# Adaptive conditioning, attention and an 8-bit feed-forward on eight cores: the loads, the start, the Hadamard stages and the instruction order rewritten

**Profiler page.** The page is one execution under the profiler, slowest core; times in us unless marked ns, Lnnn a source line. Parts: engine busy times, 40 slices in busy tenths (PEclk is TensorE's granted clock), DMA queues, the critical chain, the costliest instruction groups (busy, mean ns, idle before and its releaser), DMA issues.

```text
span 134.8 us, 3250 instructions; the slowest of 8 cores (128.0 to 134.8 us)
## 1 busy us (share of the span) xinstructions
PE 120.7 (90%) x1363; PEld 95.4 (71%) x1363; DVE 88.9 (66%) x173; ACT 74.5 (55%) x123; POOL 46.4 (34%) x46
## 2 busy tenths in 40 slices
PE   6906999999999999999999999769898969879981
PEld 2305579999999988888786797669686566637450
DVE  1116403303996563976778798895989999976872
ACT  4023333544949996985899465645942933373020
POOL 3750900000695799443837940394000000000000
PEclk9997555799999999999999999986999999999999
DMA  2798999995000047700000000000000020010102
GB/s 77 159 251 188 268 294 325 335 339 191 6 0 15 0 133 245 261 1 0 7 0 0 15 5 0 0 5 0 0 5 0 0 83 0 2 78 34 44 5 78
DMA packets 5790, 11.62 MB, mean 86 GB/s; under 512 B 656, under 2 KB 1040, under 8 KB 5776
## 3 DMA queue, kind: packets, MB, share of 16 engines
q1 hardware_dynamic: 4944, 10.10, 24.2%
q10 hardware_dynamic: 544, 1.05, 2.7%
q0 software_dynamic: 288, 0.26, 0.7%
HBM read 10.36 MB, written 1.05 MB: 85 GB/s over the span
## 4 chain that ended last, share of the span: by engine, by line
PE 70%; DVE 15%; issue 6%; DMA 3%; ACT 3%; SPq 1%; DVEq 0%
PE bank L403 34%; PE bank L546 6%; PE bank L530 5%; PE bank L360 4%; PE bank L379 4%; PE bank L509 4%; DMA cst_sb<-cst 3%; DVE hid L1080 3%; PE bank L451 3%; PE bank L396 3%; PE bank L460 2%; DVE u L1069 2%; ACT hid_upper L800 2%; PE bank L477 2%; PE bank L592 1%
## 5 line engine op out<-in xcount | busy, mean ns | idle before, releaser
L360 PE MATMUL bank<-up_w 128*128 128x512 bf16 x47 | 11.6, 380 | 0.0
L1311 POOL TENSOR_TENSOR wv_lo<-v_kd,wv_hi 128x1024 fp32r<-128x1024 f32 x2 | 4.7, 2390 | 18.2 <-ACT wv_hi L711 18.2
L403 PE MATMUL bank<-h_hi,wk_hi 128*128 128x256 f32 x32 | 10.5, 328 | 0.0
L1324 POOL TENSOR_TENSOR s<-s,srow 128x512 f32<-128x512 f32 x8 | 8.4, 1051 | 5.4 <-DVE srow L1012 5.4
L732 ACT ACTIVATE k_bd<-bank,slot_mask 128x256 f32<-128x256 f32 x16 | 6.6, 474 | 6.5 <-PE bank L403 6.4
L403 PE MATMUL bank<-h_lo,wk_hi 128*128 128x256 f32 x32 | 10.2, 319 | 0.0
L403 PE MATMUL bank<-h_hi,wk_lo 128*128 128x256 f32 x32 | 10.2, 318 | 0.0
L1296 POOL DMA_INDIRECT w_in<-w,row_idx x8 | 9.3, 1157 | 1.7 <-issue 1.5
L360 PE MATMUL bank<-y 128*128 128x512 bf16 x24 | 8.6, 533 | 1.2 <-DVE y L1146 1.2
L530 PE MATMUL bank<-q1T,up_w 128*128 128x128 bf16 x128 | 8.7, 229 | 1.1 <-DVE q1T L1061 1.1
L281 POOL TENSOR_TENSOR gT<-gT 128x256 f32<-128x256 f32 x12 | 8.5, 730 | 2.6 <-ACT gT L770 2.3
(11 more groups left out here) (135 smaller groups left out, 347.6 us busy)
## 6 DMA issues: line engine op xcount, KB each, us to landing
x_in<-x SPq DMA_DIRECT2D x4, 256.0 KB, 5.0
k_bd<-wkT ACTq DMA_DIRECT2D x2, 512.0 KB, 6.1
s<-wqT SPq DMA_DIRECT2D x1, 1024.0 KB
v_kd<-wvT SPq DMA_DIRECT2D x1, 1024.0 KB, 10.6
late<-upT SPq DMA_DIRECT2D x1, 1024.0 KB, 13.7
hid<-upT SPq DMA_DIRECT2D x1, 1024.0 KB, 16.6
late<-downT SPq DMA_DIRECT2D x1, 1024.0 KB, 5.7
hid<-downT SPq DMA_DIRECT2D x1, 1024.0 KB, 6.1
```

The source lines that it names most:

```text
L360: pe.matmul(dst, bf[:, 0:P], bf[:, 0:512], start=True, stop=True)
L403: mm = pe.matmul(dst, lhs(a, k), rhs(b, k), start=(k == 0 and n == 0), stop=(k == KC - 1 and n == 2))
L1324: pool.tensor_tensor(s[:, c % 2, heads(r), :], s[:, c % 2, heads(r), :], srow[:, 2, heads(r)].unsqueeze(2).broadcast_to([P, 8, T]), ALU.mu ...
```

**Old kernel.**

| | us |
|---|---|
| median of 3 runs | 136.0 |
| lowest, highest | 134.64, 136.99 |
| span of the profiled execution, slowest core (core 5) | 134.8 |
| spans of the 8 cores | 128.0 to 134.8 |
| busy on that core: TensorE, VectorE, ScalarE, GpSimd | 120.7, 88.9, 74.5, 46.4 |

**Task.**

```
# x: (64, 64, 512), batch b, channel c, feature t; setup scales the conditioning bias by 7.04
w = w1[subjects]; b = bias[subjects]              # one of 8 64x64 matrices and bias rows per batch
h = einsum('bct,bcd->bdt', x, w) + b[:, :, None]
q, k, v = h @ Wq.T, h @ Wk.T, h @ Wv.T            # 512x512 each, 16 heads of 32
a = softmax(q k^T / sqrt(32) + alibi, causal) v   # 64 tokens per batch
x = x + a @ Wo.T
g = einsum('bct,bcd->bdt', x, w2[conditions])     # one of 200 64x64 matrices per batch
# hbitlinear(x, w): Walsh-Hadamard transform of x over features, rows quantized to 8 bits by their
# absolute maximum; w quantized to -1, 0, 1 by its mean absolute value; then the product
u = square(relu(hbitlinear(g, w_up)))             # 1024 features, never negative
x = x + hbitlinear(u, w_down)
```

**Modification.**

- The indirect loads of w1 for tiles 0 and 1 and of the bias are gone. All 8 matrices of w1 (256 KB to both partition halves together) and the bias table come by plain DMA, and VectorE picks a batch's entry: a product with a one-hot mask, and a sum. The bias is added by one matmul over 40 partitions (high parts and low parts) for each half, instead of two.
- wk and wq are laid out and loaded in quarters by output columns, split in quarters, and the products take a quarter of wk and one of wq in turn.
- The ALiBi table is made on chip by one GpSimd product instead of a 512 KB load.
- Rounding: ScalarE writes int8, and VectorE clips that, for the two ternary weights (one clip for two passes before) and for both activations.
- The second transform's row maximum is read from entry 0: its input is never negative, so entry 0 is the plain sum and the largest. The maximum's pass, the pass that combined the last stage on VectorE and the copy `hid_upper` ahead of it are gone.
- For tiles 0 to 2 the stage of nearest blocks is done on GpSimd ahead of the matmuls (two operations of 128x512); tile 3 has it within the matmuls, 16 of 512 columns in place of 16 of 256.
- Small scales of one column move from VectorE to GpSimd (`unit1`, `back2`).
- The unused matmuls in the middle and at the end are taken out; 16 and 6 stay at the start (18 and 6 before). All engines' orders are rewritten; up_w's load follows the splits of wk and wq, as it uses their buffers.

```diff
...
+        bias_sel = u_hi[0:BIAS_ROWS, :, 0:T]
+        bias_parts = u_hi[0:BIAS_ROWS, 0, T:2 * T]
+        ones_b = u_lo[0:BIAS_ROWS, 0, :]
+        w1_table = u[:, 0:KC].rearrange("p a b -> p (a b)").rearrange("p (n d) -> p n d", n=N_SUB)
+        w1_masked = u[:, KC:FC].rearrange("p a b -> p (a b)").rearrange("p (n d) -> p n d", n=N_SUB)
+        w_int = u_near[:, :, :].rearrange("p a b -> p (a b)").bitcast(I8).rearrange("p (h n) -> p h n", h=2)
+        idle = q2_int[:, :].bitcast(BF16)
...
+            sp.dma_start(pack_sb[:, :], pack).then_inc(s_pack, 16)
+            for e in range(2):
+                sp.dma_start(w1_table[e * T:e * T + T], w1.rearrange("s c d -> c s d")).then_inc(s_table, 16)
+            load_x(0)
+            load_x(1)
+            for m in range(KC):
+                load_quarter("wk", wkT, m)
+                load_quarter("wq", wqT, m)
+            load_x(2)
+            load_x(3)
+            sp.dma_start(flat(v_kd).rearrange("p (k n) -> p k n", k=KC), wvT.rearrange("(k p) n -> p k n", p=P)).then_inc(s_wv, 16)
+            sp.wait_ge(d_wklo, KC)
+            load_ffn_weight(0, 0)
+            sp.wait_ge(p_wqlo, KC)
+            load_ffn_weight(0, 1)
+            for t, k0, k1 in WO_STAGES:
+                sp.dma_start(flat(t)[:, 0:(k1 - k0) * D].rearrange("p (k n) -> p k n", k=k1 - k0),
+                             woT.rearrange("(k p) n -> p k n", p=P)[:, k0:k1, :]).then_inc(s_wo, 16)
             for half in range(2):
-                load_ffn_weight(sp, 0, half)
-            load_w(sp, "wo", woT)
-            for half in range(2):
-                sp.wait_ge(d_fclip, half + 1)
-                load_ffn_weight(sp, 1, half)
+                sp.wait_ge(a_fround, half + 1)
+                load_ffn_weight(1, half)
...
+            def fill_idle(n):
+                pe.wait_ge(d_zero, 1)
                 for _ in range(n):
-                    pe.matmul(dst, bf[:, 0:P], bf[:, 0:512], start=True, stop=True)
-            def fill_p(c, n):
-                pe.wait_ge(d_olo, c + 1)
-                keep_clock(n, up_w[:, 0, :], bank[6])
+                    pe.matmul(bank[2], idle[:, 0:P], idle[:, 0:512], start=True, stop=True)
...
                 for e in range(2):
-                    for diag in bias_diag:
-                        pe.matmul(h_out(c)[:, e], ones_b[:, :], diag[:, 2 * c + e, :].unsqueeze(1).broadcast_to([B, KC, T]),
-                                  start=(diag is bias_diag[0]), stop=False)
+                    pe.matmul(h_out(c)[:, e], ones_b, bias_sel[:, 2 * c + e, :].unsqueeze(1).broadcast_to([BIAS_ROWS, KC, T]),
+                              start=True, stop=False)
...
+                if c < 2:
+                    pe.wait_ge(d_pick, c + 1)
+                else:
+                    pe.wait_ge(s_w1[c], 16)
...
+                group, name, m = j // JOBS, ("wk", "wq")[j % 2], j % JOBS // 2
...
+            def hadamard2(f, far):
                 if f == 0:
                     pe.wait_ge(d_had, 2)
-                pe.wait_ge(d_ulo, 2 * f + half + 1)
-                for apart in range(2):
-                    dst = bank[4 + apart][:, half * 2 * P:(half + 1) * 2 * P]
-                    for odd in range(2):
-                        for piece in (u_hi, u_lo):
-                            mm = pe.matmul(dst, piece[:, 4 * half + 2 * apart + odd, :], neighbour_signs[odd],
-                                           start=(odd == 0 and piece is u_hi), stop=(odd == 1 and piece is u_lo))
+                pe.wait_ge(d_ulo, 2 * f + far + 1)
+                dst = bank[ffn_banks[f][far]]
+                if f < LAST:
+                    for near in range(2):
+                        cols = dst.rearrange("p (m c n) -> p c m n", m=2, c=2)[:, near]
+                        for middle in range(2):
+                            for piece in (u_hi, u_lo):
+                                mm = pe.matmul(cols, piece[:, 4 * far + 2 * middle + near, :], middle_signs[middle],
+                                               start=(middle == 0 and piece is u_hi), stop=(middle == 1 and piece is u_lo))
+                else:
+                    for middle in range(2):
+                        for near in range(2):
+                            for piece in (u_hi, u_lo):
+                                mm = pe.matmul(dst, piece[:, 4 * far + 2 * middle + near, :], both_signs[middle, near],
+                                               start=(middle + near == 0 and piece is u_hi), stop=(middle + near == 2 and piece is u_lo))
                 mm.then_inc(s_f2, 1)
...
-            pe.wait_ge(d_zero, 1)
-            kept = y1[:, :].bitcast(BF16)
-            keep_clock(18, kept, bank[0])
+            fill_idle(16)
             add_bias(0)
             add_bias(1)
             cond1(0)
             cond1(1)
-            keep_clock(6, kept, bank[2])
+            fill_idle(6)
             add_bias(2)
             add_bias(3)
...
-            hadamard2(3, 0)
-            hadamard2(3, 1)
-            keep_clock(21, up_w[:, 0, :], bank[6])
+            last_turn_q2(0)
             last_turn_q2(1)
-            last_turn_q2(0)
-            fill_c(3, 2)
-            last_down()
+            down_last()
...
+            def scale_y2(f, half):
+                act.wait_ge(s_f2, 2 * f + half + 1)
+                act.wait_ge(d_scale2, f + 1)
                 if f >= 1:
-                    act.wait_ge(d_hid, 2 * f)
-                act.activation(hid_upper[:, :], bank[5], ACT.Copy).then_inc(a_upper, 1)
-            def scale_y2(f):
-                act.wait_ge(d_scale2, f + 1)
-                cols = slice(0, FF // 2 if f == LAST else FF)
-                act.activation(hid[:, f % 2, cols], hid[:, f % 2, cols], ACT.Copy, bias=MAGIC, scale=sc2[:, f % 2, 4:5]).then_inc(a_y2, 1)
+                    act.wait_ge(d_q2, 2 * f + half - 1)
+                act.activation(q2_int[:, half_ff(half)], bank[ffn_banks[f][half]], ACT.Copy, scale=sc2[:, f % 2, 5:6]).then_inc(a_y2, 1)
...
+                act.activation(w_int[:, half, :], stage[half][:, :], ACT.Copy, scale=wsum[:, n, 4:5]).then_inc(a_fround, 1)
...
+            def pick_w1(c):
+                dve.wait_ge(s_table, 32)
+                dve.wait_ge(d_own, 1)
+                if c >= 1:
+                    dve.wait_ge(d_pick, c)
+                dve.tensor_tensor(w1_masked, w1_table, own_subject[:, c, :].unsqueeze(2).broadcast_to([P, N_SUB, T]), ALU.mult).then_inc(d_masked, 1)
+                dve.wait_ge(d_masked, c + 1)
+                dve.tensor_reduce(w1_in[:, c, :], w1_masked.rearrange("p n d -> p d n"), AX.X, ALU.add).then_inc(d_pick, 1)
+            def select_bias():
+                dve.wait_ge(s_bias, 16)
+                dve.wait_ge(d_bzero, 1)
+                dve.tensor_copy(bias_parts[0:N_SUB, :], bias_raw[:, :]).then_inc(d_bias, 1)
+                dve.wait_ge(d_bias, 1)
+                dve.tensor_tensor(bias_parts[LO_ROWS, :], bias_raw[:, :], bias_parts[0:N_SUB, :].bitcast(F32), ALU.subtract).then_inc(d_bias, 1)
+                dve.wait_ge(d_bias, 2)
+                dve.wait_ge(d_ownb, 1)
+                dve.tensor_tensor(bias_sel, bias_parts.bitcast(F32).unsqueeze(1).broadcast_to([BIAS_ROWS, B, T]),
+                                  own_batch[:, :].unsqueeze(2).broadcast_to([BIAS_ROWS, B, T]), ALU.mult).then_inc(d_bsel, 1)
...
-            def clip_low(n, half):
+            def clip(n, half):
                 dve.wait_ge(a_fround, 2 * n + half + 1)
-                dve.tensor_scalar(ffn_half(n, half), ffn_stage(half), MAGIC, -1.0, ALU.subtract, ALU.max).then_inc(d_fclip, 1)
-            def clip_high(n, half):
-                dve.wait_ge(d_fclip, 2 * n + half + 1)
-                dve.tensor_scalar(ffn_half(n, half), ffn_half(n, half), 1.0, None, ALU.min).then_inc(d_fready, 1)
+                dve.tensor_scalar(ffn_half(n, half), w_int[:, half, :], 1.0, -1.0, ALU.min, ALU.max).then_inc(d_fready, 1)
...
-            def last_stage(f, n):
-                dve.wait_ge(a_upper, f + 1)
-                by_pairs = "p (far n) -> p far n"
-                dve.tensor_tensor(hid[:, f % 2, :].rearrange("p (far two n) -> p far two n", far=2, two=2)[:, :, n],
-                                  bank[4].rearrange(by_pairs, far=2), hid_upper[:, :].rearrange(by_pairs, far=2),
-                                  (ALU.add, ALU.subtract)[n]).then_inc(d_hid, 1)
-            def max2(f):
-                dve.wait_ge(d_hid, 2 * f + 2)
-                dve.tensor_reduce(sc2[:, f % 2, 0:1], hid[:, f % 2, :], AX.X, ALU.max, apply_absolute_value=True).then_inc(d_max2, 1)
...
             def scale2(f):
-                dve.wait_ge(d_fold1, f + 1)
-                dve.wait_ge(d_max2, f + 1)
-                dve.tensor_scalar(sc2[:, f % 2, 2:3], sc2[:, f % 2, 0:1], sc2[:, f % 2, 1:2], EPS, ALU.mult, ALU.max).then_inc(d_lim2, 1)
+                dve.wait_ge(s_f2, 2 * f + 1)
+                dve.wait_ge(p_floor, f + 1)
+                if f >= 2:
```

(93 more changed lines are left out.)

772 lines of the change are left out of this document (374 added, 398 removed).

**Predicted.** Bounds: TensorE's bias wait and half clock at the start, TensorE's chain to 80 us, then TensorE, ScalarE and a busy VectorE. 136.0 - 9 - 2 - 5 - 3 gave 117, stated as 118 us for ScalarE; 8 in 10 between 112 and 125.

**Effect.** The edit saved 5.6% of the run time.

| | before | after |
|---|---|---|
| median, us (6 runs each) | 136.17 | 128.12 |
| lowest, highest | 134.64, 137.79 | 127.48, 130.15 |
| ratio, 95% interval | | 0.944 [0.937, 0.952] |
| spans of the 8 cores, profiled execution | 128.0 to 134.8 | 120.7 to 126.4 |

The change made the kernel faster by 5.6%, or 8.05 us. Forecast were 118 us, 112 to 125: the direction was right, the size was not.

What follows compares the result with a forecast made beforehand.

Steps and rivals of the forecast that it cites:

- The start: 9 us forecast: Start of the kernel: first q or k product from 19.51 to near 12 us, gain 7.5, plus up to 2.5 from the clock.
- the half-clock stretch: Start: TensorE at a granted clock of 0.50 until 23.5 us; losing part of it was worth up to 2.5 us.
- 2 us for unused matmuls: Middle: unused matmuls on the chain of waits, taken out, are worth about 2 us.
- The way to a slower kernel that the forecast named: After 80 us: gaps drop the clock to 0.50, GpSimd's stage delays tiles; 140 us; slower by over 2% given 0.03.
- VectorE: 16 us less forecast: VectorE loses last-stage passes 5.2 us, the maximum's 4.9, one up_w clip 2.7 and small operations, mostly after 80 us.
- 5 and 3 us forecast: 5 us from VectorE's lighter load, mostly after 80 us; 3 us at the end from the earlier scale and overlapped rounding.
- The 5 us for VectorE's lighter load: Middle: some 16 us off VectorE, partly the limit after 80 us, with latency given back to GpSimd; counted as 5.
- The latency that GpSimd's nearest stage costs: Middle: GpSimd's nearest stage gives back latency for tiles 0 to 2; no separate size given.
- a scale from the first half overlaps with the second: End: scale follows the first half of a transform, rounding overlaps with its second half; 3 us less.
- The 19 us of the forecast: Whole kernel: the terms 9, 2, 5 and 3 us taken from 136.0, giving 117 us, stated as 118.

**Why the prediction missed its range.**

**What made the kernel faster.** The time fell from 136.17 to 128.12 us. The main cause is that the second scale comes from entry 0 of the row, ready after half a transform, in an order built on it: with the maximum computed again the whole gain was gone. Neither of the two does it alone: in the old order a scale from entry 0 gave 0.7 us, within noise, and in the new order with the maximum computed again the time was 139.4 us, no faster than before (ratio 1.011), and the feed-forward part, from the first tile's up-projection to the last matmul, took 58.8 us instead of 47.4. With two VectorE passes of the same length put in but the early scale kept, the part took 51.4 us and the kernel 132.3. The second cause is the earlier start: the first attention product came at 14.3 us instead of 18.4 on the median core, and with w1 gathered again for the first two tiles it came at 18.0 and the time was 130.5. How much of the start is the bias's, which the old kernel waited for until 11 us, was not measured. On the median core the start gained 4.1 us, the attention part lost 1.5 and the feed-forward part gained 4.2 (52.7 to 47.4 us, of which 1.1 is a transform that moved out of it). The loads in quarters, the ALiBi table made on chip and the int8 clips were not tested apart.

**The start: 9 us forecast, 4.1 measured.** The forecast had the first product at 12 us and the half-clock stretch mostly gone. First, the w1 table's 256 KB landed at 7.3 us, and a pick took 0.70 us for the product and 1.02 for the sum over strided entries, where I had 0.69 for each; then come the conditioned tile, copies and the split, so that even the cores at full clock began at 13.5 to 13.9. Secondly, TensorE still idled while the table landed and the picks ran, 7.4 to 9.2 us and 9.9 to 11.1 us on the slowest core, and behind that four of the eight cores fell to a granted clock of 0.50 for 3.4 to 6.8 us. The slowest core did the second group of six unused matmuls in 2.46 us, one at full clock 1.24 for five. Thirdly, holding the clock gave little of it back: with both gaps filled by unused matmuls no core fell before 19.5 us, and the kernel took 127.6 us at the median, 125.4 at the lowest, against 128.1. Then it was loads: the slowest core waited 1.8 us for x of tile 2, and with x moved ahead of half the weights the time stayed at 127.8, the waits going to quarters of wq and wk and to the down-projection's weight. I had counted no price for loads that come earlier all at once, on a kernel that moves 11.33 MB on each core. The Trainium skill, in "TensorE: Matmul & The Clock Gate", Part 1, says that the number of matmuls at the lower clock at a kernel's start varies from run to run. The fall here comes at about 11 us, behind idle time and not at the first matmul, and it too varies: 4 of 8 cores of one execution are on either side.

**The middle: 2 us for unused matmuls, and nothing was left of it.** Through the attention part the lead did not grow but shrank, from 4.1 us to 1.5 (1.1 of that because a transform of tile 1 was moved into it). The step that failed is taking a filler's length on the chain as its price. TensorE's order waits for the softmax and for copies whether or not it is filled: between the first scores and the first up-projection 2.4 us of fillers went, and TensorE's idle time rose from 0.5 to 1.7 us on the median core. In the kernel before, taking all fillers behind the start out gave 138.4 us instead of 136.2 (ratio 0.991 to 1.035), with a granted clock of 0.81 or 0.82 on all eight cores from the last tile's up-projection on, where it had been 1.00. The way to a slower kernel that the forecast named, gaps that lower the clock, was thus real in the old order, but small. In the changed kernel that stretch stayed at 1.00 without fillers, as TensorE is nearly full there (0.7 us idle of 15.2).

**VectorE: 16 us less forecast, 7.0 measured.** It was busy 88.9 us before and 81.9 after. The passes that the forecast took off (the transform's last stage, the maximum, one clip of up_w) are gone. But the picks cost 3.4 us, and instructions that read SBUF while GpSimd works became longer: the split of a quarter of wk took 0.68 us alone and up to 1.37 beside GpSimd's own subtraction, `gT`'s two-input passes went from 420 to 758 ns and the clip of `q` from 406 to 829. GpSimd's busy time rose from 46.4 to 65.1 us, so these overlaps are what the change made. For `gT` and `q` a run shows it: without GpSimd's nearest stage both took 422 ns again. That GpSimd is the cause for the split of wk too is read from the overlap. The Trainium skill, in "GPSIMD Engine Reference", Specifications, has GpSimd share its SBUF interfaces with VectorE, with contention for VectorE instructions of two SBUF inputs or in a 2-port perf mode; the longer splits of wk, which have two SBUF inputs, agree with it.

**The feed-forward part and the end: 5 and 3 us forecast, 4.2 together measured (5.3 with the moved transform).** The 5 us for VectorE's lighter load came from a wrong reason: VectorE's busy share of nine tenths was read as a limit. In the old order 4.9 us less of VectorE time gave only 0.7 us, as the scale there still waited for both halves of the transform and a pass behind them. In the new order nearly the same VectorE time, 5.0 us put in as idle passes, cost 4.0 us, and the later scale more than that, some 7. The latency that GpSimd's nearest stage costs was named and given no price: without that stage the part took 43.6 us instead of 47.4. It stands on a chain of GpSimd alone between the last softmax and the third tile's first transform, with 2.68 us for tile 0's stage and 2.4 us for four scales of one column with the waits between them. The end gained 0.6 us, not 3: from the last transform to the end of the span it is 12.2 us instead of 12.8, because TensorE is full there. The last transform's twice as long matmuls (8 in 1.9 us and 8 more) and the transform and two down-projections of earlier tiles now fill its last 18 us, and the scale's shorter chain hides behind them.

**What was right.** The direction, and that a scale from the first half overlaps with the second. A check that the sum lacked: TensorE's needed work stays the same (100.5 us before, 101.1 after), so idle and unused time is all there is to gain. The 19 us of the forecast would have needed it to fall from 34.3 us to about 15; it fell to 25.3.

**What to carry to other kernels.**

Price a removed pass by what waits for its result, not by its engine's busy share: the same pass, with the wait it brings, was worth 0.7 us in one order and 9 to 11 in another, and an order tuned to an early value can't be judged apart from it. A filler matmul on the chain of waits need not be time that can be had back; look for what ends the wait that it covers. Work moved to GpSimd was paid three times here: its own slower pass, its place in GpSimd's queue ahead of the next tile's work, and longer VectorE instructions beside it.

**What the runs showed of the hardware.**

- VectorE's `wk_lo` (128x512, two SBUF inputs) took 0.68 us with GpSimd idle and 1.36 us when a GpSimd subtraction of 1.29 us had begun 0.47 us before it. Nearly the whole overlap came on top: 0.68 us for an overlap of 0.82, 0.44 for one of 0.57.
- A VectorE sum of two columns of one element took 1252 ns in the changed kernel and 128 before. On all eight cores the first of the two lay beside GpSimd's subtraction for wo (1.5 us) and the second beside one of the softmax (1.0 us), and each ended with it.
- The other way round, a GpSimd product of one column took 1.23 us on the chain, beside 0.27 for its neighbours: on all eight cores it lay beside two VectorE passes of two SBUF inputs (`u_lo`) and ended 0.05 us after the second.
- An indirect load of one 128x64 block took 8.71 us to land with all plain loads issued at once. In the kernel before, where the load of wq was held back, the first block, issued at 4.2 us, had landed by 9.4 on core 0.
- TensorE's granted clock fell to 0.50 at 11.4 to 12.0 us on four cores of one execution and not on the others. The first of the two gaps before it was 1.4 to 2.8 us long on the cores that fell and 0.8 to 1.7 on those that didn't, so its length alone doesn't tell them apart. With the gaps filled the clock stayed at 1.00 until 19.5 us on all eight, in two kernels.
